# Two dense attentions of a transformer stack: narrow products side by side at the start and end, four score banks and single key banks in the loop

**Profile.** The page is one execution under the profiler, slowest core; times in us unless marked ns, Lnnn a source line. Parts: engine busy times, 40 slices in busy tenths (PEclk is TensorE's granted clock), DMA queues, the critical chain, the costliest instruction groups (busy, mean ns, idle before and its releaser), DMA issues.

```text
span 4759.7 us, 145988 instructions
## 1 busy us (share of the span) xinstructions
PE 4342.8 (91%) x66028; PEld 2488.3 (52%) x66028; DVE 3414.1 (72%) x3983; ACT 2192.3 (46%) x2409; POOL 3080.7 (65%) x1726
## 2 busy tenths in 40 slices
PE   7999899986899999999999996799999999999998
PEld 3444443343555555555555553455555555555554
DVE  5465656555778778877778875677777777877874
ACT  1242234431455555555555552355545545545553
POOL 0010000011999898889889980799888888988884
PEclk8699889987999999999999997899999999999999
DMA  2000000000111211111111111011111111111111
GB/s 78 1 1 1 0 1 1 1 0 24 28 31 31 56 27 54 32 31 52 30 54 31 31 33 51 18 32 31 54 29 31 54 28 54 31 51 31 30 29 31
DMA packets 78536, 144.58 MB, mean 30 GB/s; under 512 B 18776, under 2 KB 24992, under 8 KB 76384
## 3 DMA queue, kind: packets, MB, share of 16 engines
q1 hardware_dynamic: 77920, 135.23, 11.0%
HBM read 39.75 MB, written 1.05 MB: 9 GB/s over the span
## 4 chain that ended last, share of the span: by engine, by line
PE 57%; POOL 26%; issue 9%; DVE 7%; ACT 1%; DMA 0%; SPq 0%; POOLq 0%; DVEq 0%
POOL arena L1701 9%; PE psum L1288 8%; POOL arena L1694 7%; POOL arena L1707 6%; PE psum L682 5%; PE psum L1319 5%; PE psum L1305 4%; PE psum L1357 4%; PE psum L1257 3%; PE psum L1338 3%; PE psum L1403 3%; PE psum L1352 3%; PE psum L725 2%; POOL rstd L1712 2%; PE psum L708 2%
## 5 line engine op out<-in xcount | busy, mean ns | idle before, releaser
L1701 POOL TENSOR_TENSOR arena<-arena,minus_half 128x16 f32<-128x16 f32 x384 | 1133.0, 2951 | 32.0
L1694 POOL TENSOR_TENSOR arena<-arena 128x1024 f32<-128x1024 f32 x384 | 907.0, 2362 | 16.9 <-DVE arena L1579 16.9
L1575 DVE TENSOR_TENSOR arena<-psum,arena 128x1024 f32<-128x1024 f32 x384 | 467.9, 1218 | 412.1 <-ACT arena L1457 412.1
L1707 POOL TENSOR_TENSOR arena<-arena 128x1024 f32<-128x1024 f32 x384 | 733.7, 1911 | 42.6
L1463 ACT ACTIVATE arena<-psum 128x1024 f32<-128x1024 f32 x384 | 392.2, 1021 | 293.3 <-PE psum L1305 293.3
L1457 ACT ACTIVATE arena<-psum 128x1024 f32<-128x1024 f32 x384 | 391.9, 1021 | 257.1 <-PE psum L1288 252.6
L1579 DVE TENSOR_TENSOR arena<-psum,arena 128x1024 f32<-128x1024 f32 x384 | 466.5, 1215 | 48.6 <-PE psum L1305 47.7
L1305 PEld LDWEIGHTS psum<-w_ident,arena 128*128 128x128 f32 x3072 | 353.0, 141 | 283.1 <-POOL arena L1707 144.7
L1490 ACT ACTIVATE arena<-psum 128x1024 f32<-128x1024 f32 x192 | 196.5, 1024 | 596.4 <-PE psum L1319 596.4
L1338 PE MATMUL psum<-arena 64*64 64x32 f32 x24576 | 416.7, 221 | 55.1 <-issue 55.0
L1586 DVE TENSOR_REDUCE arena<-arena 128x16 f32<-128x1024 f32 x384 | 464.8, 1210 | 2.8
(11 more groups left out here) (270 smaller groups left out, 7300.4 us busy)
## 6 DMA issues: line engine op xcount, KB each, us to landing
arena<-arena SPq DMA_DIRECT2D x672, 128.0 KB
deep_wqkv<-in_deep_wqkv SPq DMA_DIRECT2D x6, 1536.0 KB, 7.4
arena<-in_deep_wqkv SPq DMA_DIRECT2D x6, 1536.0 KB, 7.4
arena<-arena SPq DMA_DIRECT2D x96, 64.0 KB
deep_wo<-in_deep_wo SPq DMA_DIRECT2D x6, 512.0 KB, 7.4
arena<-in_deep_wo SPq DMA_DIRECT2D x6, 512.0 KB, 7.4
deep_w<-in_deep_w SPq DMA_DIRECT2D x6, 341.0 KB, 7.6
arena<-in_deep_w SPq DMA_DIRECT2D x6, 341.0 KB, 7.5
```

What stands on the lines that cost most here:

```text
L1575: nc.vector.tensor_tensor(turned[:, hs, :].rearrange("p h (a e) -> p h a e", a=2), swapped, sin, ALU.mult).then_inc(de.deep_rope_parts, 1)
L1694: nc.gpsimd.tensor_tensor(roped[:, hs, :], roped[:, hs, :], turned[:, hs, :], ALU.add).then_inc(de.deep_summed, 1)
L1701: nc.gpsimd.tensor_tensor(h_inv[a % 2][:, hs], h_inv[a % 2][:, hs], minus_half[:, :], ALU.pow).then_inc(de.deep_inv_ready, 1)
L1707: nc.gpsimd.tensor_tensor(roped[:, hs, :], roped[:, hs, :], over(h_inv[a % 2][:, hs], [P, LHEADS, LD]), ALU.mult).then_inc(de.deep_roped, 1)
```

**Timings so far.**

| what | value |
|---|---|
| median of 3 runs | 4751.29 us (4750.31 to 4755.04) |
| profiled execution, its own time | 4761.42 us |
| its span; mean granted clock | 4759.7 us; 0.954 |
| busy PE, VectorE (DVE), ScalarE (ACT), GpSimd (POOL) | 91%, 72%, 46%, 65% of the span |
| mqa: first norm product, first scores, first sum, next sublayer | 98.92, 172.55, 402.07, 433.42 us |
| rope: the same | 543.54, 622.49, 912.27, 943.62 us |
| mqa, steady: from one turning of the maxima (L690) to the next | 13.3 us for a set of 4 groups |
| rope, steady: the same | 17.1 us |

**Computes.**

```python
def _L0_attn_ref(x, Wc_down, Wq_up, Wkv_up, Wc_proj):
    ...
    latent = x @ Wc_down
    q = (latent @ Wq_up).reshape(Bsz, Tlen, N_HEAD, HEAD_DIM)
    kv = latent @ Wkv_up
    k, v = (kv[..., :HEAD_DIM], kv[..., HEAD_DIM:])
    ...
    att = jnp.einsum('bthd,bsd->bhts', q, k) * scale
    att = jnp.where(causal[None, None], att, -jnp.inf)
    att = jax.nn.softmax(att, axis=-1)
    y = jnp.einsum('bhts,bsd->bthd', att, v).reshape(Bsz, Tlen, C)
    return y @ Wc_proj
def _L1_attn_ref(x, Wq, bq, Wk, bk, Wv, bv, Wo, bo):
    ...
    q, k, v = proj(Wq, bq), proj(Wk, bk), proj(Wv, bv)
    q = _apply_rope(q, cos, sin) * scale
    k = _apply_rope(k, cos, sin)
    attn = jax.nn.softmax(jnp.einsum('bhsd,bhtd->bhst', q, k), axis=-1)
    out = jnp.einsum('bhst,bhtd->bhsd', attn, v)
    ...
    return jnp.einsum('bsd,ed->bse', out, Wo) + bo
```

**Change tried.** The norms of both attentions are now made as those of the other sublayers: statistics of all four units together. In the beginnings the widening products, which had 64 or 128 rows, become two products of 64 rows (mqa) or four of 32 rows (rope) side by side, each into its own bank, and ScalarE takes two banks at a time. In the loop scores go round four banks, each key has a bank of its own (three of them; once no more scores are made, keys go round all seven), each exponential covers one head, the keys follow five groups behind instead of six, and the mixing is in two halves of its columns, one behind each half group. A plan (`laid_keys`) computes which use of a bank each key waits for. In the ends the sums over 4 x 128 rows become four products of 32 columns side by side.

```diff
-        LAG = 6
-        MIX_LAG = LAG + 2
-        SLOTS = GROUPS * NB + MIX_LAG
-        SCORE_BANKS = 3
+        def da_xn(b):
+            return z[:, b * T:(b + 1) * T]
+
+        LAG = 5
+        SCORE_BANKS, KEY_BANKS = 4, 3
+
+        def mix_lag(causal):
+            return LAG + 2 if causal else LAG + 1
+
+        def slots(causal):
+            return ATTENDED + mix_lag(causal)
...
+        def laid_keys():
+
+            held, key_at, after = {}, [], []
+            for i in range(ATTENDED + LAG):
+                for half in range(2):
+                    m0 = SETS * (i - LAG) + 2 * half
+                    order = [("score", bank_use[i, 2 * half])] if i < ATTENDED else []
+                    order += [("key", m) for m in (m0, m0 + 1) if 0 <= m < SETS * ATTENDED]
+                    if i < ATTENDED:
+                        order.append(("score", bank_use[i, 2 * half + 1]))
+                    if half == 0 and turn_of(i) is not None:
+                        order.append(("score", bank_use[i, "turn"]))
+                    for kind, at in order:
+                        if kind == "score":
+                            b = at % SCORE_BANKS
+                        else:
+                            b = SCORE_BANKS + at % KEY_BANKS if i < ATTENDED else at % (SCORE_BANKS + KEY_BANKS)
+                            key_at.append(b)
+                            after.append(held.get(b))
+                        held[b] = (kind, at)
+            return key_at, after
+
+        key_at, key_after = laid_keys()
...
+        def latent_pe(pe, q, b, N):
+            pe.wait_ge(qn.qn_normed, NB * q + (b + 3 if b < 2 else b + 1))
...
+        def latent_wide_pe(pe, b, N):
+
+            pe.wait_ge(da.latent_kept, N.latent_kept + b + 1)
+            lat = da_lat[:, b % 2, :]
+            for s in range(0, SETS, 2):
+                if b >= 1:
+                    pe.wait_ge(da.wide_kept, N.wide_kept + 3 * (b - 1) + s // 2 + 1)
+                apart(pe)
+                for r in range(2):
+                    r64 = slice(64 * r, 64 * r + 64)
+                    last = nc.tensor.matmul(bank(s + r), w.mqa_q[r64, s + r, :], lat[r64, :], start=True, stop=True)
...
+        def rope_wide_pe(pe, b, m, N):
+
+            i = 2 * b + m
+            pe.wait_ge(da.rope_step, N.rope_step + 6 * b + 3 * m + 3)
+            if i >= 1:
+                pe.wait_ge(da.wide_kept, N.wide_kept + 2 * i)
+            apart(pe)
+            for s in range(SETS):
+                r32 = slice(32 * s, 32 * s + 32)
+                last = nc.tensor.matmul(bank(s), w.ra_widen[r32, s, :], da_cos[r32, 2 * (b % 2) + m, :], start=True, stop=True)
+            last.then_inc(da.wide_ready, 1)
+
+        def dense_prepare_pe(pe, u, q, causal, N):
+            quad_stats_pe(pe, u, q, dense)
+            for b in range(NB):
+                quad_spread_pe(pe, q, b)
+            if causal:
+                latent_pe(pe, q, 0, N)
+                latent_pe(pe, q, 1, N)
+                for b in range(NB):
+                    latent_wide_pe(pe, b, N)
+                    if b + 2 < NB:
...
+                        rope_wide_pe(pe, b - 1, 1, N)
+                    rope_values_pe(pe, q, b, 0, N)
+                    rope_values_pe(pe, q, b, 1, N)
+                    rope_rot_pe(pe, b, N)
+                    rope_values_pe(pe, q, b, 2, N)
+                    rope_values_pe(pe, q, b, 3, N)
+                    rope_wide_pe(pe, b, 0, N)
+                rope_wide_pe(pe, NB - 1, 1, N)
 
...
             pe.wait_ge(da.banks_free, N.banks_free + max(v - SCORE_BANKS, bank_use[i - 1, 3]) + 1)
+            held = [m for m in range(SETS * ATTENDED) if key_at[m] == v % SCORE_BANKS and m < SETS * (i - LAG) + 2]
+            if held:
...
+                kind, last = key_after[m]
+                if kind == "score":
+                    pe.wait_ge(da.banks_free, N.banks_free + last + 1)
+                else:
+                    pe.wait_ge(da.probs_ready, N.probs_ready + last + 1)
             apart(pe)
-            for at in range(2):
-                j = KEY_ORDER[2 * half + at]
-                r32, to = slice(32 * j, 32 * j + 32), bank(3 + 2 * (m % 2) + at)
...
+        def dense_mix_pe(pe, causal, group, part, N):
+
             b, s, kt = group // GROUPS, group // TILES % SETS, key_tile(causal, group)
             q0 = kt * P if causal else 0
             first, last_ = group % TILES == 0, group % TILES == TILES - 1
-            if causal:
-                pe.wait_ge(da.later_zeroed, N.later_zeroed + group + 1)
...
+                    pe.wait_ge(da.y_kept, N.y_kept + group // TILES)
             apart(pe)
             for at in range(SETS):
                 j = KEY_ORDER[at]
                 c0 = 0 if causal else s * P + 32 * j
-                last = nc.tensor.matmul(bank(7)[32 * j:32 * j + 32, q0:T], da_V[:, b * TILES + kt, c0:c0 + 32],
-                                        probs_of(group)[:, at, q0:T], start=first, stop=last_, skip_group_check=True)
-            last.then_inc(da.pv_done, 1)
+                last = nc.tensor.matmul(bank(7)[32 * j:32 * j + 32, lo:hi], da_V[:, b * TILES + kt, c0:c0 + 32],
+                                        probs_of(group)[:, at, lo:hi], start=first, stop=last_, skip_group_check=True)
+            if hi == T:
+                last.then_inc(da.pv_done, 1)
...
-                        if turn_of(i) is not None:
-                            dense_max_pe(pe, i, N)
-                    if i < GROUPS * NB:
+                    if i < ATTENDED:
                         dense_scores_pe(pe, causal, i, 2 * half, N)
-                    if 0 <= i - LAG < GROUPS * NB:
-                        dense_keys_pe(pe, causal, i - LAG, half, N)
-                    if i < GROUPS * NB:
+                    if 0 <= i - LAG < ATTENDED:
+                        dense_keys_pe(pe, causal, i - LAG, 2 * half, N)
+                        if half == 0:
+                            dense_keys_pe(pe, causal, i - LAG, 1, N)
+                    if i < ATTENDED:
                         dense_scores_pe(pe, causal, i, 2 * half + 1, N)
+                    if half == 1 and 0 <= i - LAG < ATTENDED:
+                        dense_keys_pe(pe, causal, i - LAG, 3, N)
+                    if i >= mix_lag(causal):
+                        dense_mix_pe(pe, causal, i - mix_lag(causal), half, N)
+                    if half == 0 and turn_of(i) is not None:
+                        dense_max_pe(pe, i, N)
...
             for to, lhs, done in ((2 * (b % 2), w.da_den, da.den_ready), (2 * (b % 2) + 1, w.da_own, da.ysum_ready)):
                 for s in range(SETS):
-                    last = nc.tensor.matmul(bank(to), lhs[:, s, :], da_Q[:, b * SETS + s, :], start=(s == 0), stop=(s == SETS - 1))
+                    r32 = slice(32 * s, 32 * s + 32)
+                    last = nc.tensor.matmul(bank(to)[r32, :], lhs[:, s, r32], da_Q[:, b * SETS + s, :], start=True, stop=True)
                 last.then_inc(done, 1)
 
...
                 act.wait_ge(da.pv_done, N.pv_done + group - 2)
             act.wait_ge(da.keys_ready, N.keys_ready + m + 1)
-            nc.scalar.activation(probs_of(group)[:, 2 * half:2 * half + 2, q0:T], banks(3 + 2 * (m % 2), 2)[:, :, q0:T],
-                                 ACT.Exp).then_inc(da.probs_ready, 1)
+            nc.scalar.activation(probs_of(group)[:, at, q0:T], bank(key_at[m])[:, q0:T], ACT.Exp).then_inc(da.probs_ready, 1)
```

More of the change, by code:

```diff
@@ L184, in ln_dve_rstd @@
[L184 to L196, removed]
@@ L563, in program @@
         top[0] = early
[L564 to L567, removed]
+        dense = Norm(new(NB, T), new(NB, T))
+        top[0] = early
+        da_cos = new(2 * 2, T)
+        da_bias = new(2 * 2, T)
+        top[0] = early
+        da_lat = new(2, T)
         top[0] = early
         da_inv, da_y = [new(T) for _ in range(2)], [new(T) for _ in range(2)]
-        LAG = 6
@@ new lines, in rope_in_pe, with rope_rot_pe @@
+        def rope_in_pe(pe, q, b, N):
+            pe.wait_ge(qn.qn_normed, NB * q + b + 1)
+            if b >= 1:
+                pe.wait_ge(da.rope_step, N.rope_step + 6 * b)
+            for m, wt in enumerate((w.ra_wq, w.ra_wk)):
+                nc.tensor.matmul(bank(4 + m), wt[:, :], da_xn(b), start=True, stop=True).then_inc(da.qk_ready, 1)
+        def rope_rot_pe(pe, b, N):
+            for m in range(2):
+                pe.wait_ge(da.bias_kept, N.bias_kept + 2 * b + m + 1)
+                nc.tensor.matmul(bank(4 + m), w.rot8[:, :], da_bias[:, 2 * (b % 2) + m, :], start=True, stop=True).then_inc(da.rot_ready, 1)
@@ L715, in dense_mix_pe @@
             first, last_ = group % TILES == 0, group % TILES == TILES - 1
-            if causal:
-                pe.wait_ge(da.later_zeroed, N.later_zeroed + group + 1)
-            pe.wait_ge(da.probs_ready, N.probs_ready + 2 * group + 2)
-            if first and group >= TILES:
-                pe.wait_ge(da.y_kept, N.y_kept + group // TILES)
```

(103 more changed lines are left out.)

283 lines of the change are left out of this document (84 added, 199 removed).

**Effect.** Run time went down by 2.6%.

The changed kernel takes 4630.55 us (median of 4 runs, 4619.88 to 4635.53) beside 4753.16 us before (median of 4): a ratio of 0.9738, 95% interval 0.9719 to 0.9758, 122.6 us less. The profiled executions stand further apart, 4761.42 and 4619.88 us, spans 4759.7 and 4618.2: 141.5 us less.

The account below looks back on a forecast made before the run. Engines waiting for one another through banks, none full, bound the attention loops; sublayers run serially. Savings 35 + 20 + 22 + 24 + 20 = 121 us: 4751 - 121 = 4630 us, range 4575 to 4695.

Parts of the forecast that it names:

- the path: Whole kernel: all the savings lie on the path that sets the end, since the sublayers run one after another.
- The beginnings: Starts of both attentions, 73.6 and 79.0 us: one shared norm and side-by-side widening products give 51 and 55, saving 22 and 24.
- The ends: Sum products at each attention's end become narrow, four abreast; VectorE's reciprocal and multiplication then bound it: 10 us less each, 20 in all.
- The loops: Steady part: rope group 4.01 to 3.45 us, 64 groups save about 35; latent 1.2 off each of 16 sets, 20 us.
- a fourth score bank: Rope loop: takes out the fourth score product's wait for the first reduction's bank, about 0.6 us in a group.
- single key banks: Attention loops: they add ScalarE starts; ordered waits were named only in the case for a slower kernel.
- The halved mixing: Attention loops: mixing in two halves shortens the gap ahead of the next scores but adds weight loads; no separate size given.
- The strongest way to the other side: Halved mixes, single keys, ordered waits cost 1.1 us in 128 groups: attentions lose 140, time about 4825; slower 0.03.

**Why the prediction was right, and which of its terms were not.**

**The total.** It forecast 4630 us, 121 us less than 4751. The median is 4630.55, 122.6 less than the 4753.16 measured beside it. The direction and the path (every stage of the two attentions stands in line, so each microsecond counts) were right. That the number met is in part luck: one term was too large by 34 us, one too small by 13, and a gain in unchanged sublayers that it did not have in its sum filled the gap.

**The main cause.** The shorter beginnings of the two attentions are the largest part of the gain. The attentions got 101.7 us shorter in the profiled executions: the beginnings 58.8 us (72.2 to 36.1 and 79.0 to 56.3), the ends 21.6 us (31.4 to 20.5 and 31.4 to 20.7), the loops 21.3 us (230.9 to 220.7 and 289.7 to 278.6). Most of the gain is thus in the beginnings, and not in the loops, where the prediction had put the largest part.

**The beginnings: forecast 46 us, measured 58.8.** The mechanism was right: one norm for four units instead of four chains of square, variance, root, reciprocal and spread, and products side by side. With the widening products one after another again, and all else kept, the beginnings took 42.9 and 74.1 us: side by side is worth 24.6 us, and 34.2 are left for the shared norm, its order and the higher clock, which no run tells apart. The part that was undersized is the latent attention, 36 us against 22. One reason is visible in the granted clock of its beginning, before and after (stretch, us, busy times of PE, PEld, DVE, ACT and POOL, granted clock, DMA share, GB/s):

```profile
98.90:171.10 72.20, 65.21 (x152) 31.23 (x152) 7.37 (x16) 19.61 (x34) 0.00 (x0) 0.57 0.00 0
```

```profile
99.20:135.30 36.10, 35.03 (x152) 22.54 (x153) 6.92 (x13) 15.59 (x22) 0.00 (x0) 0.82 0.00 0
```

Its mean granted clock went from 0.57, near the lower of the two levels (1.2 of 2.4 GHz), to 0.82, so the same products also became shorter. How much of the 36 us that is was not measured by itself. Single profiles differ there: the same beginning took 78.3 us, at a granted clock of 0.52, in the kernel before with 128 semaphore increments behind the attentions, and 34.0 to 36.2 us in four kernels that begin as the changed one does (34.0 at 0.89 with three score and four key banks). For the rotary widening the Trainium skill (TensorEngine Tiling (Array Packing), Tiling Modes) states that different tiles of the array load weights and multiply in parallel, with four tiles of 32 rows. The trace agrees: four products of 32 rows, two passes each, take 1.07 to 1.14 us together, four of 128 rows took 3.54 us, both at a granted clock of 1.00.

**The ends: forecast 20 us, measured 21.6.** The step was right in mechanism and size. The eight sum products of a unit were the chain; now VectorE's reciprocals of 3.4 us are. With the wide sums put back alone both ends took 31.4 us again and the kernel 4654.5 us, 20 to 24 us more.

**The loops: forecast 55 us, measured 21.3. This is the step that failed.** The prediction took 0.56 us off a rotary group (4.01 to 3.45); the groups came to 3.80 us (a set of 16.30 us, less 1.09 for the turning, by four). It took 1.2 us off a latent set; it lost only 0.12 (13.31 to 13.19).

The step that failed is that a fourth score bank takes the wait of the fourth score product out and so gives 0.6 us a group. The second half group of a rotary group did go from 2.04 to 1.07 us, but hardly by that bank. With four score banks and three key banks and the mixing in one piece the eight products of a group took 3.11 us, no less than the 3.01 before: the wait for VectorE's reduction had become one for ScalarE's exponential, on the key side. With three score banks, four key banks and the halved mixing that half group took 1.22 us, so the fourth score bank is worth 0.15 us of the 0.97 there. And it was taken from the keys: with three single key banks the second key of the first half group must wait until ScalarE has done the exponential of the key three before, and that half group rose from 0.97 to 1.48 us. In its sum the prediction counted single key banks as more ScalarE starts; their ordered waits stood only in its case for the other side. With three score banks and four key banks the sets fell to 15.87 and 12.43 us, from 16.30 and 13.19, though the whole kernel was not measurably faster. So the seven banks are one resource: a bank given to one side is a wait on the other, and the sum of the two waits is what moves. No run took the single keys or the shorter lag by themselves.

In the latent attention even the 10.2 us of its loop are mostly not the new order. Its first scores and first two sets gave 7.8 us, and there the granted clock was 0.71, 0.67 and 1.00 after the change and 0.50, 0.50 and 0.85 before (first scores, first set, second set). The sets behind them gave 0.8 us together and the last stretch 1.5. In three other kernels with the same loop instructions (widening one after another, wide sums, and 128 semaphore increments behind the attentions) the loop took 229.6 to 229.7 us, only 1.2 less than before: there its last stretch was granted 0.52 to 0.53 and took 21.5 to 21.7 us instead of 13.6. The profile of the changed kernel is the lucky one here, by 9 us.

**The halved mixing.** The prediction counted it as a shorter gap at the cost of weight loads. The cost is small (0.57 + 0.57 us against 1.00). The gain is what makes the loops shorter at all: with the mixing in one piece the sets went to 17.53 and 14.14 us, the loops grew by 20.6 and 14.3 us and the kernel took 4684.5 us. The mixing products are the only large work of TensorE that needs no score or key bank, so put between the two half groups they fill the time in which VectorE and ScalarE empty the banks. With four score and three key banks but the mixing in one piece the rotary loop was even longer (299.2 us) than before the change (289.7).

**The strongest way to the other side** was slower halves and single keys that cost 1.1 us in each of 128 groups (4825 us). It did not come so: the first half group did get 0.5 us longer by the wait for a key bank, but the second got 0.97 us shorter.

**What was missing: the unchanged sublayers.** In the profiled executions 39.8 us of the 141.5 come from code that the change does not touch, 31 of them from the second deep sublayer (1806.0 to 1775.0 us). Between the medians, where the whole difference is 122.6 us, that part would be about 21 us if the attentions gave the same there, and about 30 us if the latent loop took 229.7 us as in the three kernels named. In that sublayer TensorE waited 77 us for nothing visible ahead of its many small products before the change and 34 us after. A shift of TensorE's stream by 128 semaphore increments, and nothing else, took the kernel before from 1806.0 to 1774.8 us there, and the changed kernel from 1775.0 to 1793.7 us. These are waits for instructions: in eight profiles all 308 of them longer than 0.7 us ended 1.15 to 1.71 us after a packet of TensorE's instruction queue had landed, while such packets land every 7.1 to 7.2 us on average. So this part of the gain is a side effect of where the block ends fall in TensorE's stream, and not of the attentions' new shape. The Trainium skill (Runtime: NRT & Kernel Launch, Instruction fetch mechanics) states that TensorE's instructions are refilled in blocks of 16 KiB (256 instructions) by the sequencer's own DMA queue, and that this is mostly hidden. The block size agrees with the trace (8.60 MB in 525 packets of the instruction queue before, 16.4 KB each, for 134,354 instructions). By count the trace agrees: 174 of the 236 blocks of that stretch before the change, and 210 after it, were not followed by a wait over 0.7 us. The others cost 73 and 27 us.

**What to carry to other kernels.**

Where PSUM banks are shared out between two engines that empty them, write down for each product which earlier use of its bank it waits for and who ends that use, on both sides, before counting the gain of moving a bank; then place work that needs no such bank between the groups that do. Count the serial chains at the start and end of a stage first: they gave 80 of the 102 us here. And before a change of 0.5% in a long unrolled program is put down to its idea, compare the lengths of the sublayers that it does not touch, and look for waits of TensorE without a releaser in runs of small products.

**What the runs showed of the hardware.**

- The same instructions at the end of the latent loop ran at a granted clock of 1.00 in the changed kernel and at 0.53 in the kernel with wide sums, where TensorE had been busy for at least 38.9 of the 40 us before at a clock of 1.00 in both. It makes the last stretch, from the last turning of the maxima to the first sum product, 21.7 us instead of 13.6. The same fall stands in the profiles of the kernels with serial widening (0.52) and with the shifted stream (0.53). The start of the same loop was granted 0.67 to 0.71 in the changed kernel and 0.50 to 0.53 with three score and four key banks: the first two turnings stood 15.96 us apart instead of 12.8. Single profiles can so differ by 8 us in a stage whose instructions are the same.
- TensorE's instructions arrived in packets of 256. In runs of small float32 products (64 rows) it stood idle for up to 2.9 us; of the 308 such stops over 0.7 us in the second deep sublayer of eight profiles, every one ended 1.15 to 1.71 us after a packet had landed.
- 128 semaphore increments in a row in TensorE's stream stood 0.154 us apart, and moved what followed by 20.7 us. Single increments between products did not show: products with one between them start 0.01 us apart (724.46 and 724.47).
- 128 such increments ahead of the first deep sublayer changed the stretch of the second, 1.8 ms long, by -31 us in one program and by +19 us in another.
